# Biasing k and v of two chunks on TensorE, and a new order of the step from projection to attention

### What is the reference?

```python
a = layernorm(x)
q = relu(a @ Wq.T + bq); k = relu(a @ Wk.T + bk); v = a @ Wv.T + bv       # split into heads
q_ = concat(q * sin, q * cos); k_ = concat(k * sin, k * cos)              # by position
kv = einsum('nld,nlm->ndm', k_, v)                                        # over the whole sequence
z = 1 / maximum(einsum('nld,nd->nl', q_, k_.sum(1)), 1e-4)
o = (einsum('nld,ndm->nlm', q_, kv) * z) @ Wo.T + bo
x1 = x + layernorm(o)
h = s0 * concat(n, -n) @ w(k0), n = layernorm(x1); h = 2 * relu(h)         # 256 -> 1024
h = 2 * relu(s1 * h @ w(k1)); h = s2 * h @ w(k2)                          # 1024 -> 1024 -> 256
out = x1 + layernorm(h)
```

### What was edited?

For chunks 8 and 10 (NB and NB+2) the bias is added by TensorE: one more product per tile multiplies a matrix that holds 2/128 everywhere by the bias row, held in 64 partitions in its rounded form and in 64 as the remainder. ScalarE then takes k with a relu and v, twice with its position scale, straight from PSUM (`keep_kv`); the columns of ones beside v are scaled by GpSimd (`scale_ones`). Chunk 9 and all later ones keep the old way, with their counts on the semaphores moved. In the step between pass and loop k, v and q of chunk 9 are all projected ahead of feed-forward 0, with four banks for k and v, eight filler products are left out, and the order of the work is new on TensorE, ScalarE and VectorE.

```diff
 
 OUT_SCALE = 8.0 / H1_SCALE
+SHARE_BITS = int(np.float32(2.0 / P).view(np.uint32))
 
 
 def shape_tables():
...
                     passes(banks[h][:], [((wq_hi[:, k, m], wq_lo[:, k, m]), (xt_hi[:, k, :], xt_lo[:, k, :]))
                                       for k in range(KE)]).then_inc(s_qp, 1)
 
-            def project_kv(a, t, banks, second=lambda: None):
+            def project_kv_biased(a, t, banks):
+
                 if t >= len(banks):
-                    pe.wait_ge(s_kv, a * T + t - len(banks) + 1)
+                    pe.wait_ge(s_vs, (a * T + t - len(banks) + 1) * 2)
+                m = slice(t * P, (t + 1) * P)
+                dst = banks[t % len(banks)][:]
+                passes(dst, [((xt_hi[:, k, m], xt_lo[:, k, m]), (wkv_hi[:, k, :], wkv_lo[:, k, :]))
+                             for k in range(KE)], more=True)
+                mm(dst, share[:], bkv_hl[:], False, True).then_inc(s_kvp, 1)
+
+            def project_kv(a, t, banks, second=lambda: None, direct=0):
+                if t >= len(banks):
+                    pe.wait_ge(s_kv, (a - direct) * T + t - len(banks) + 1)
                 m = slice(t * P, (t + 1) * P)
                 passes(banks[t % len(banks)][:], [((xt_hi[:, k, m], xt_lo[:, k, m]), (wkv_hi[:, k, :], wkv_lo[:, k, :]))
                                       for k in range(KE)], second=second).then_inc(s_kvp, 1)
...
             def sum_kv(a, t):
                 pe.wait_ge(s_kr, a * T + t + 1)
                 pe.wait_ge(s_vs, (a * T + t + 1) * 2)
+                if t == 0 and isinstance(a, int) and a in (NB, NB + 2):
+                    pe.wait_ge(s_one, a // 2 - NB // 2 + 1)
                 for u in range(NP):
                     j = u % (P // PW)
                     r = slice(j * PW, (j + 1) * PW)
...
             close_acc()
 
             spare = [wp[0], wp[1], acc[0], acc[1]]
+            late = [wp[0], wp[1], ffp[0], ffp[1]]
             pe.wait_ge(s_kvt, 1 * 3)
             scaled(0)
             attend(0, ffp)
             pe.wait_ge(s_xtl, (NB + 1) * KE)
+            pe.wait_ge(s_zero, 5)
+            pe.wait_ge(s_blo, 1)
             for t in range(T):
-                project_kv(NB, t, spare)
+                project_kv_biased(NB, t, spare)
             pe.wait_ge(s_den, 4)
             project_q(NB, ffp)
+            pe.wait_ge(s_vs, (NB * T + 2) * 2)
+            transpose_x(NB + 1)
             pe.wait_ge(s_q, (NB + 1) * KE)
             idle_products(12, ffp[0])
             project_o(0, ffp)
-            pe.wait_ge(s_kv, NB * T + 2)
-            transpose_x(NB + 1)
-            pe.wait_ge(s_kv, NB * T + 4)
+            pe.wait_ge(s_vs, (NB * T + 4) * 2)
             scaled(1)
             attend(1, acc)
+            pe.wait_ge(s_xtl, (NB + 2) * KE)
+            project_kv(NB + 1, 0, late, direct=1)
+            project_kv(NB + 1, 1, late, direct=1)
             pe.wait_ge(s_ob, KE)
-            idle_products(8, ffp[0])
-            pe.wait_ge(s_xtl, (NB + 2) * KE)
-            pe.wait_ge(s_ob, KE)
-            project_kv(NB + 1, 0, ffp)
+            project_kv(NB + 1, 2, late, direct=1)
+            project_kv(NB + 1, 3, late, direct=1)
+            pe.wait_ge(s_den, 8)
+            project_q(NB + 1, acc)
+            pe.wait_ge(s_kv, NB * T + 2)
             transpose_x2(0)
-            project_kv(NB + 1, 1, ffp)
             pe.wait_ge(s_ffw, 6)
             pe.wait_ge(s_x2l, KE)
-            pe.wait_ge(s_kv, (NB + 1) * T + 1)
-            hidden(0, 0, w0, x2_hi, x2_lo, KE)
-            pe.wait_ge(s_kv, (NB + 1) * T + 2)
-            for n in range(1, 8):
+            pe.wait_ge(s_kv, NB * T + T)
+            for n in range(8):
                 hidden(0, n, w0, x2_hi, x2_lo, KE)
             layer1(0, 0)
-            project_kv(NB + 1, 2, wp)
-            project_kv(NB + 1, 3, wp)
-            layer1(0, 1)
-            pe.wait_ge(s_den, 8)
+            pe.wait_ge(s_q, (NB + 2) * KE)
             open_acc()
             sums(NB)
-            layer1(0, 2)
-            pe.wait_ge(s_kv, (NB + 2) * T)
-            project_q(NB + 1)
-            layer1(0, 3)
-            pe.wait_ge(s_q, (NB + 2) * KE)
+            layer1(0, 1)
             pe.wait_ge(s_att, 2 * KE)
             scaled(2)
             attend(2)
-            layer1(0, 4)
+            layer1(0, 2)
             pe.wait_ge(s_den, 12)
             project_o(1)
+            layer1(0, 3)
             sums(NB + 1)
-            layer1(0, 5)
             pe.wait_ge(s_ob, 2 * KE)
             transpose_x(NB + 2)
+            layer1(0, 4)
+            pe.wait_ge(s_xtl, (NB + 3) * KE)
+            project_kv_biased(NB + 2, 0, wp)
+            project_kv_biased(NB + 2, 1, wp)
+            layer1(0, 5)
+            project_kv_biased(NB + 2, 2, wp)
+            project_kv_biased(NB + 2, 3, wp)
             layer1(0, 6)
-            pe.wait_ge(s_xtl, (NB + 3) * KE)
-            project_kv(NB + 2, 0, wp)
-            project_kv(NB + 2, 1, wp)
+            pe.wait_ge(s_vs, (NB + 3) * T * 2)
+            project_q(NB + 2)
             layer1(0, 7)
-            project_kv(NB + 2, 2, wp)
-            project_kv(NB + 2, 3, wp)
+            pe.wait_ge(s_q, (NB + 3) * KE)
+            transpose_x2(1)
+            sums(NB + 2)
             pe.wait_ge(s_att, 3 * KE)
             layer2(0, 0)
-            pe.wait_ge(s_kv, (NB + 3) * T)
-            transpose_x2(1)
             layer2(0, 1)
-            pe.wait_ge(s_hl, 2 * KF - 1)
             pe.wait_ge(s_x2l, 2 * KE)
-            hidden(1, 0, w0, x2_hi, x2_lo, KE)
-            project_q(NB + 2)
-            sums(NB + 2)
+            transpose_x(NB + 3)
             layer2(0, 2)
-            pe.wait_ge(s_q, (NB + 3) * KE)
-            transpose_x(NB + 3)
             layer2(0, 3)
-            pe.wait_ge(s_hl, 2 * KF)
-            hidden(1, 1, w0, x2_hi, x2_lo, KE)
             pe.wait_ge(s_xtl, (NB + 4) * KE)
-            for n in range(2, 8):
-                hidden(1, n, w0, x2_hi, x2_lo, KE)
+            layer0(1)
 
             def both(f, last):
 
...
 
-            def scale_v(a, t, pos):
-                act.wait_ge(s_kv, a * T + t + 1)
+            def keep_kv(a, t, pos, banks):
+
+                act.wait_ge(s_kvp, a * T + t + 1)
+                act.wait_ge(s_acc, a * T)
+                kv_t = banks[t % len(banks)]
+                nc.scalar.activation(k_f[:, t, :], kv_t[:, 0:E], ACT.Relu).then_inc(s_kr, 1)
+                for s in range(2):
+                    at = pos_cols[:, pos, t, s:s + 1]
+                    nc.scalar.activation(v_f[:, t, :, s, 0:PW], kv_t[:, E:2 * E].rearrange("p (j c) -> p j c", c=PW),
+                                         ACT.Copy, scale=at).then_inc(s_vs, 1)
+
+            def scale_v(a, t, pos, direct=0):
+                act.wait_ge(s_kv, (a - direct) * T + t + 1)
                 if not isinstance(a, int) or a > 0:
                     act.wait_ge(s_acc, a * T + t - T + 1)
                 for s in range(2):
...
+            nc.scalar.activation(bkv_hl[:], bkv_row[:], ACT.Copy).then_inc(s_bhi, 1)
...
                 scale_v(a, t, a)
             split_x(NB)
 
+            spare = [wp[0], wp[1], acc[0], acc[1]]
+            std(ln_a, NB + 1)
+            norm_x(NB + 1)
+            for t in range(T):
+                keep_kv(NB, t, 0, spare)
             act.wait_ge(s_sc, 9)
             split_att(0, 0)
             keep_q(NB, 0, ffp)
+            split_x(NB + 1)
             split_att(0, 1)
-            std(ln_a, NB + 1)
-            norm_x(NB + 1)
-            scale_v(NB, 0, 0)
-            scale_v(NB, 1, 0)
             std(ln_o, 0)
             norm(ln_o, 0, ob, ob, s_on)
-            split_x(NB + 1)
-            scale_v(NB, 2, 0)
             std(ln_2, 0)
             norm(ln_2, 0, ob, x1n, s_xn2)
             split_x2(0)
-            scale_v(NB, 3, 0)
-            for n in range(0, 10):
+            hidden(0, 0)
+            keep_q(NB + 1, 1, acc)
+            for n in range(1, 8):
                 hidden(0, n)
             split_att(1, 0)
-            scale_v(NB + 1, 0, 1)
-            scale_v(NB + 1, 1, 1)
-            hidden(0, 10)
-            keep_q(NB + 1, 1)
-            scale_v(NB + 1, 2, 1)
-            scale_v(NB + 1, 3, 1)
+            hidden(0, 8)
+            for t in range(T):
+                scale_v(NB + 1, t, 1, 1)
             split_att(1, 1)
-            hidden(0, 11)
+            hidden(0, 9)
             std(ln_a, NB + 2)
             norm_x(NB + 2)
-            hidden(0, 12)
+            hidden(0, 10)
             std(ln_o, 1)
             norm(ln_o, 1, ob, ob, s_on)
+            hidden(0, 11)
+            split_att(2, 0)
+            split_x(NB + 2)
+            std(ln_2, 1)
+            hidden(0, 12)
+            norm(ln_2, 1, ob, x1n, s_xn2)
+            keep_kv(NB + 2, 0, 2, wp)
+            keep_kv(NB + 2, 1, 2, wp)
             hidden(0, 13)
-            split_x(NB + 2)
-            split_att(2, 0)
-            std(ln_2, 1)
+            split_att(2, 1)
+            std(ln_a, NB + 3)
```

(163 more changed lines are left out.)

### What does the profiler show before the change?

The page is one execution under the profiler, slowest core; times in us unless marked ns, Lnnn a source line. Parts: engine busy times, 40 slices in busy tenths (PEclk is TensorE's granted clock), DMA queues, the critical chain, the costliest instruction groups (busy, mean ns, idle before and its releaser), DMA issues.

```text
span 988.0 us, 18342 instructions
## 1 busy us (share of the span) xinstructions
PE 958.8 (97%) x6901; PEld 565.1 (57%) x6901; DVE 662.4 (67%) x1432; ACT 422.3 (43%) x835; POOL 100.2 (10%) x124
## 2 busy tenths in 40 slices
PE   8999889899999999999999999999999999999997
PEld 5777545565655656565564646464646464646544
DVE  6897878857568585766848485858585858575333
ACT  4677354353445354444433343434343333334232
POOL 0110110202020020201002020202020202000000
PEclk9999999999999999999999999999999999999999
DMA  7122020021210302121110303020202121111010
GB/s 239 48 64 85 12 76 23 1 86 23 86 22 20 86 0 85 21 64 22 31 46 12 81 6 83 11 74 15 69 26 59 35 50 42 22 42 22 1 22 22
DMA packets 16868, 45.29 MB, mean 46 GB/s; under 512 B 3520, under 2 KB 6336, under 8 KB 16832
## 3 DMA queue, kind: packets, MB, share of 16 engines
q1 hardware_dynamic: 14672, 36.95, 11.4%
q0 software_dynamic: 2160, 7.87, 5.0%
HBM read 28.56 MB, written 16.25 MB: 45 GB/s over the span
## 4 chain that ended last, share of the span: by engine, by line
PE 82%; DVE 11%; issue 4%; ACT 2%; DMA 1%; POOL 0%; DVEq 0%; ACTq 0%; SPq 0%; POOLq 0%
PE ffp L358 44%; PE wp L358 17%; PE yp L358 13%; PE yp L430 3%; DVE att L1073 2%; PE acc L399 2%; DVE att L1068 2%; PE wp L450 1%; DVE ln_stats L956 1%; PE wp L376 1%; DVE h_lo L951 1%; DMA xa<-x 1%; DVE att L1078 1%; ACT h_hi L761 1%; PE wp L430 1%
## 5 line engine op out<-in xcount | busy, mean ns | idle before, releaser
L358 PE MATMUL ffp<-h_hi,w 128*128 128x512 f16 x1024 | 388.8, 380 | 4.5 <-DVE h_lo L951 4.5
L358 PE MATMUL ffp<-h_lo,w 128*128 128x512 f16 x1024 | 388.1, 379 | 0.0
L951 DVE SCALAR_TENSOR_TENSOR h_lo<-ffp,h_hi 128x512 f16<-128x512 f32 x192 | 130.5, 683 | 209.4 <-ACT h_hi L761 209.4
L761 ACT ACTIVATE h_hi<-ffp 128x512 f16<-128x512 f32 x192 | 113.9, 593 | 275.7 <-PE ffp L358 275.6
L358 PEld LDWEIGHTS ffp<-h_hi,w 128*128 128x128 f16 x1024 | 100.1, 98 | 140.9 <-DVE h_lo L951 22.2
L358 PEld LDWEIGHTS ffp<-h_lo,w 128*128 128x128 f16 x1024 | 100.3, 98 | 111.0
L358 PE MATMUL yp<-w,h_hi 128*128 128x256 f16 x496 | 110.7, 273 | 0.0
L358 PE MATMUL yp<-w,h_lo 128*128 128x256 f16 x496 | 110.4, 273 | 0.0
L1073 DVE RECIPROCAL att<-att 128x512 f32<-128x512 f32 x32 | 107.2, 3351 | 0.4
L1410 POOL DMA_DIRECT2D out<-fo x15 | 13.4, 892 | 580.8 <-ACT fo L767 580.8
L745 ACT ACTIVATE v_f<-kv,pos_cols 128x264 f32<-128x264 f32 x128 | 56.4, 509 | 13.0 <-DVE kv L1008 12.0
(11 more groups left out here) (184 smaller groups left out, 1439.6 us busy)
## 6 DMA issues: line engine op xcount, KB each, us to landing
pos_rows<-pos_rows_in SPq DMA_DIRECT2D x16, 512.0 KB, 4.4
x1n<-x SPq DMA_DIRECT2D x16, 512.0 KB, 3.3
xa<-x SPq DMA_DIRECT2D x15, 512.0 KB, 3.3
out<-x1n SPq DMA_DIRECT2D x15, 512.0 KB, 5.0
out<-fo POOLq DMA_DIRECT2D x15, 512.0 KB, 5.3
h_hi<-k SPq DMA_DIRECT2D x2, 512.0 KB, 8.8
xa<-x SPq DMA_DIRECT2D x2, 256.0 KB, 2.9
qsc<-wkv_t SPq DMA_DIRECT2D x1, 512.0 KB, 4.6
```

The lines of the kernel that those rows point to most:

```text
L358: return nc.tensor.matmul(dst, lhs, rhs, start=start, stop=stop)
L761: nc.scalar.activation(dst, hidden_bank(n)[:], ACT.Relu).then_inc(s_hh, 1)
L951: return nc.vector.scalar_tensor_tensor(out=dst, in0=src, scalar=scalar, in1=hi, op0=sign_op, op1=ALU.subtract)
```

### How long did it take before?

| | us |
|---|---|
| median of 3 runs (985.89 to 988.36) | 987.55 |
| the profiled execution's own time | 989.72 |
| its span | 988.0 |
| TensorE (PE) busy | 958.8 (97%) |
| VectorE (DVE) busy | 662.4 (67%) |
| ScalarE (ACT) busy | 422.3 (43%) |
| reciprocals of the attention, 128x512, 32 of 3351 ns | 107.2 |
| v scaled, 128x264, 128 of 509 ns | 56.4 |

### What was expected?

Between first pass and full loop, VectorE's chains were taken to leave TensorE two holes. Gains of 14 us against costs of 1, 0.5 and 4 us gave 8.5 us less: 979 us, range 973.5 to 984.5.

### Did it help?

New time over old: 0.9937, so faster.

The changed kernel takes 981.03 us, the median of 5 runs (980.81 to 982.78); the kernel before took 987.55 us in 5 (985.89 to 989.85). The ratio is 0.9937, 95% interval 0.9923 to 0.9951: 6.2 us less, between 4.8 and 7.6.

The account below looks back on a forecast made before the run.

Parts of the forecast that it names:

- holes at 101 to 135 and 180 to 210 us: Between first projection pass and steady loop, TensorE was said to be empty for 7.9 us and 5.7 us, behind VectorE's chains.
- Two tiles of k and v and the q of chunk 9: Projection products moved from a full stretch of TensorE into its empty time at 101 to 135 us: 5.5 us less.
- Two biases of 0.68 us off VectorE's chain: At 101 to 135 us, in the chain through chunk 0's attention, two bias operations leave VectorE: 1.5 us less.
- one tile's products off the way to the transposes of x2: At 101 to 135 us, a tile's products (1.96 us) no longer stand ahead of these transposes: 2 us less.
- 3 us of waits on k and v: At 180 to 210 us, TensorE's waits on biased k and v give way to short ScalarE work: 3 us less.
- 2 us of clock: At 180 to 210 us, part of the 3.3 us lost to the lowered clock comes back: 2 us less.
- New waits of 4 us: TensorE, arriving earlier, waits 1.5 us before o of chunk 9 and 2.5 us before k and v of chunk 10.
- Half a us at the start: One VectorE operation added at the kernel's start: 0.5 us more.
- 1 us of bias products: Eight added bias products on TensorE, 0.23 us each, four of them on the path: 1 us more.

Follow-up runs that it names:

- the first experiments: Four kernels: new order without the bias, 985.03 us; bias without the order, 987.78; changed kernel with chunk 9's products moved back, 986.00; changed kernel with short reciprocals, 980.25.

### Why was the prediction right in direction and size, and which terms were off?

The forecast was 979 us with a range of 973.5 to 984.5; the change brought the kernel from 987.55 to 981.03 us. Direction and range held, and the gain was 6.2 us (4.8 to 7.6 by the interval) where 8.5 were forecast.

The main cause of the gain is the new order of the step, which puts two tiles of chunk 9's k and v and its q into a hole of TensorE. With these products alone put back behind the first groups of layer 1, and filler products in their place, the kernel took 986.00 us, 5.0 more than the changed kernel; all the rest of the change is then worth 1.2 us. The order needs the bias on TensorE for its full worth: with the new order and the bias left on VectorE (at the places chosen for it) it took 985.03 us, a gain of 2.1 us; with the bias moved and the old order 987.78 us, no gain. The two parts bring 6.2 us together and about 1 us as a sum of their single effects (by the ratios 2.1 less and 1.3 more, the latter with zero in its interval; by the medians 2.5 less and 0.3 more). What the order lacks without the bias is in large part clock: its ten runs went from 982.05 us at a mean granted clock of 0.996 to 987.77 at 0.987.

Point by point:

- **TensorE has holes at 101 to 135 and 180 to 210 us, and the loop behind is full.** Right. The step ends at 211.49 us instead of 220.85 in the traces, and the 767 us behind it are as long as before.
- **Two tiles of k and v and the q of chunk 9, moved into the first hole, are worth 5.5 us.** Right; 5.0 us measured by moving them back.
- **Two biases of 0.68 us off VectorE's chain, and one tile's products off the way to the transposes of x2, are worth 3.5 us.** Too high by 1.3. Feed-forward 0 begins at 134.42 us instead of 136.59, 2.2 us earlier. The chain brought 0.5 us where 1.5 were forecast: the norm of x1 begins at 129.51 us instead of 129.99, as the additions that the statistics of x1 wait for begin 0.8 us earlier on GpSimd (124.46 us instead of 125.22), and the maxima of chunk 1 (2.85 us), which the new order puts on VectorE ahead of these statistics, give 0.3 back. The tile's 1.96 us were six products partly at half clock; at full clock six take 1.4. And the product tile that no longer stands ahead of the transposes had a twin behind them that covered the split of x2; without it TensorE stands 1.6 us in the open, between transposes and feed-forward.
- **In the second hole 3 us of waits on k and v and 2 us of clock.** The waits on k and v were 2.4 and 0.2 us, so that term was about right; the hole as a whole was worth more. From 182.6 to 204.0 us it also had gaps of 1.1 us (for the low part of chunk 10's transposed x) and 2.0 us (for the low part of feed-forward 1's input), 5.7 in all, and 3.3 us lost to half clock. From 180 to 210 us TensorE is now busy for 30.00 us at a clock of 1.00, but the gap of 1.1 us has only moved forward and grown: it is the wait of 4.1 us of the next point. That the waits on k and v went with the order and not with the shorter way out of PSUM is shown by two kernels: with the order alone TensorE didn't wait between 180.0 us and the loop; with the bias alone the wait on VectorE's bias (2.4 us) turned into one of 3.2 us on ScalarE, whose k and v evictions stood behind the norm of x1.
- **New waits of 4 us, by the estimate, because TensorE arrives earlier at the attention of chunks 9 and 10, whose reciprocals and maxima stay on VectorE.** The step that was mis-sized, and its reason was mostly wrong. The attention in this part of the kernel is that of chunks 0 to 2; chunks 8 to 10 are only projected. The waits measured 1.0 us ahead of the output product of chunk 1 (estimated 1.5) and 4.1 us ahead of k and v of chunk 10 (estimated 2.5), and 1.7 us of half clock behind the latter: 6.8 us. The prediction gave VectorE's reciprocals and maxima as the reason. For the short wait that holds in part: it is for the maxima of chunk 2, and with the four reciprocals of chunks 1 and 2 cut to an eighth of their columns it fell to 0.5 us. The long one was still 4.1 us, and the kernel 0.8 us shorter (980.25). The long wait comes from the place of one operation: the low part of chunk 10's transposed x stood on VectorE behind the statistics of x1 of chunk 1, which wait for an output product, a norm on ScalarE and additions on GpSimd. Moved ahead of them, with the load of no engine changed, it left a wait of 1.2 us, the clock stayed up, and the kernel took 977.82 us, 3.2 less than the changed one.
- **Half a us at the start and 1 us of bias products.** The start shows nothing of it: the first pass ends at 101.3 us in both traces. But from trace to trace the step begins up to 2.2 us apart, so half a us couldn't be seen. The bias products are there, at 0.23 us each.

The medians differ by 6.5 us and the traces by 9.4 us in the step because the profiled execution of the kernel before, at 989.72 us, is 2.2 us above its median. That kernel is not equally fast each time: over the 25 runs of it beside the first experiments its span went from 983.7 to 988.2 us, with mean granted clocks of 0.997 to 0.991. The clock is only a part of that, as the 17 runs at 0.994 alone went from 983.7 to 987.4 us; the rest is open. The changed kernel stayed within 2 us over 5 runs.

Of the half clock, the rows show: behind waits of 4.1 us TensorE ran at 0.50 and behind those of 1.0 to 1.6 us in the changed kernel at 1.00. Behind waits of 2.4 and 2.0 us in the kernel before it ran at 0.50 and 0.52. Behind 1.5 and 1.6 us, with only eight transposes between them, in the kernel with the order alone, it ran at 0.50 too, and behind 3.2 us in the kernel with the bias alone it ran at 1.00. So the length of one wait alone doesn't decide it. The Trainium skill, "TensorE: Matmul & The Clock Gate", Part 1, calls the ratio binary, half or full rate depending on how busy TensorE has been recently. By that rule the rows at 0.50 and 1.00 are its two levels and those between are stretches with both, and the traces agree: 6 products in 2 us at 0.50, 10 or 11 at 1.00.

### What carries over to other kernels?

Work moved into a hole of the engine that limits the kernel is worth its full length only if what it waits for and what waits for it still fit; here the order needed the shorter way out of PSUM for its full worth, and the shorter way alone brought nothing. When a wait names a busy engine, follow its queue back from the operation that is waited for, and look at what runs beside each long link: here ScalarE's norm was nearly as long as VectorE's reciprocal, so over 10 us less of reciprocals left the wait at 4.1 us, and a change of place took it to 1.2. Count what comes behind a wait as well: here 4.1 us of it cost 1.7 us more at half clock.

### What did the runs show of the hardware?

A small operation of VectorE was held by GpSimd, once in each of two traces. The difference of statistics (ln_d, L985) has two operands in SBUF and takes 0.16 or 0.17 us in its other 15 places; while GpSimd multiplied q by the sines it took 0.46 us in the changed kernel and 0.94 us in the one with short reciprocals, and ended when GpSimd's did. VectorE's row and GpSimd's from the trace with short reciprocals:

```profile
168.28 0.94 DVE L985 TENSOR_TENSOR ln_d<-ln_stats 128x4 f32<-128x4 f32 x1
...
166.70 2.49 POOL L1410 TENSOR_TENSOR qsc<-q_all,pos_rows 128x512 f32<-128x512 f32 x2
```

One ends at 169.22 us, the other at 169.19. The statistics themselves, with one operand, ran beside GpSimd unhindered (1.40 us for four in both). The Trainium skill, "SBUF — State Buffer", "SBUF: two separate sides", says that VectorE operations with two SBUF inputs and GpSimd share a port pair by an exclusive lock, held for a whole instruction; by that rule a short operation waits out a long one, and the trace agrees with these ends.

A reciprocal over 64 columns took 0.55 us and over 512 columns 3.35 us, which makes 6.3 ns per column and about 0.15 us besides, an estimate from these two widths.
